# Order of the TensorE program in the steady groups: x1 rows, scatter transpose and gathered-row transposes

### What does this kernel compute?

```python
# graph layer, on layernorm(x)
g_x1 = fusion_att @ x @ W3.T + b3
x1   = x + g_x1 + (no_self_att @ g_x1) @ W4.T + b4
# routed layer, on x1
normed = ln(x1, g1, b1);  scores = sigmoid(normed @ Wr + br)
idx    = top_k(-scores, k=10)                # 10 of the 64 rows of a graph
attn   = softmax(q @ kk.T / sqrt(dh)) @ v @ Wo + bo      # used in the rows idx
mix    = (normed + scores * pooled) @ Wm + bm            # used in all others
h   = x1 + where(idx, attn, mix)
out = x1 + h + gelu(ln(h, g2, b2) @ W1 + bf1) @ W2 + bf2
```

### What was edited?

In the steady calls the x1 rows of `a` move ahead of the transposes of the gathered rows of `b`. The scatter transpose moves from behind the first W3 product (`once_mapped`) to right ahead of those transposes, and writes the free last 128 columns of the bank that they use (`early=True`). Its copy on ScalarE moves to behind the copy of the transposes. The context rows then follow the first W3 product directly. `drain` is unchanged.

```diff
@@ ScalarE, both @@
                             k_take(b, (2,))
                             sel_rows_take(b)
                             sel_take(b)
+                            st_take(b, usual, True)
                         if nxt is not None:
                             t_take(nxt, (0,))
@@
                             u_rows_take(b, 2)
                             ctx_take(b)
-                            st_take(b)
                         if nxt is not None:
                             v3_take(nxt, (0,))
@@ TensorE, both @@
                             keys(b, (2,))
                             gather(b)
                             pooled_rows(b)
-                            gather_t(b)
                         if a is not None:
                             x1_rows(a, nxt is not None)
                         if b is not None:
+                            scatter_t(b, usual, True)
+                            gather_t(b)
+                        if b is not None:
                             picked_queries(b)
@@
                         if nxt is not None:
                             once_mapped(nxt, (0,))
                         if b is not None:
-                            scatter_t(b)
                             context_rows(b)
```

### What did one profiled run look like?

One profiled execution on the slowest core, in us unless ns is written; L12 is line 12 of the kernel. 1 busy time (PEld: TensorE's weight loads), 2 busy tenths in 40 slices (PEclk: granted clock), 3 DMA queues, 4 the chain that ended last, 5 costly groups with the idle time before them and its releaser, 6 DMA issues.

```text
span 1794.1 us, 34282 instructions
## 1 busy us (share of the span) xinstructions
PE 1762.3 (98%) x13365; PEld 1500.9 (84%) x13365; DVE 1134.9 (63%) x2739; ACT 653.8 (36%) x1271; POOL 72.4 (4%) x71
## 2 busy tenths in 40 slices
PE   7999999999999999999988999999999999999999
PEld 5788878788787788787766999999999999999998
DVE  3787878878788787787775544544444444444543
ACT  2555454454544454444543222212222222222221
POOL 3000000000000000000000000000000000000000
PEclk8999999999999999999998999999999999999999
DMA  5101111111111111111312011111110111111010
GB/s 150 60 19 39 57 49 44 36 45 48 56 38 47 43 38 56 38 56 36 124 54 71 19 46 43 53 53 53 53 50 20 35 53 53 53 53 53 31 40 18
DMA packets 66839, 88.84 MB, mean 50 GB/s; under 512 B 12066, under 2 KB 66340, under 8 KB 66788
## 3 DMA queue, kind: packets, MB, share of 16 engines
q1 hardware_dynamic: 64880, 87.63, 14.5%
q0 software_dynamic: 560, 0.29, 0.1%
q10 hardware_dynamic: 1348, 0.21, 0.1%
HBM read 50.37 MB, written 37.75 MB: 49 GB/s over the span
## 4 chain that ended last, share of the span: by engine, by line
PE 92%; ACT 5%; DVE 1%; issue 1%; DMA 1%; SPq 0%; POOL 0%; ACTq 0%; DVEq 0%
PE bank L1420 27%; PE bank L313 22%; PE bank L455 22%; PE bank L1611 3%; PE bank L1515 2%; PE bank L1640 2%; PE bank L1577 2%; PE bank L1588 2%; PE bank L1472 1%; ACT xt_f L656 1%; PE bank L1622 1%; PE bank L301 1%; ACT xt L655 1%; PE bank L1528 1%; ACT kT L728 1%
## 5 line engine op out<-in xcount | busy, mean ns | idle before, releaser
L455 PE MATMUL bank<-w2s,hid 128*128 128x384 f32 x2304 | 437.1, 337 | 2.1 <-issue 2.1
L455 PEld LDWEIGHTS bank<-w2s,hid 128*128 128x128 f32 x2304 | 404.5, 188 | 16.0 <-issue 2.7
L391 ACT ACTIVATE kT<-bank,hb 128x512 f32<-128x512 f32 x192 | 132.2, 689 | 631.0 <-PE bank L313 631.0
L326 DVE CAST hid<-kT 128x512 fp32r<-128x512 f32 x192 | 82.1, 428 | 416.2 <-ACT kT L391 416.2
L313 PE MATMUL bank<-nht,w1s 128*128 128x512 f32 x864 | 216.3, 395 | 0.0
L313 PEld LDWEIGHTS bank<-nht,w1s 128*128 128x128 f32 x864 | 160.6, 188 | 30.5 <-issue 0.6
L313 PE MATMUL bank<-wk,w1s 128*128 128x512 f32 x576 | 149.5, 394 | 0.0
L328 DVE TENSOR_TENSOR hid<-kT,hid 128x512 fp32r<-128x512 f32 x192 | 133.0, 693 | 6.6
L313 PEld LDWEIGHTS bank<-wk,w1s 128*128 128x128 f32 x576 | 106.6, 187 | 17.5
L1420 PE MATMUL bank<-w3t,xt 128*128 128x384 f32 x576 | 116.6, 347 | 0.0
L1420 PEld LDWEIGHTS bank<-w3t,xt 128*128 128x128 f32 x576 | 98.1, 188 | 18.3 <-issue 16.5
(11 more groups left out here) (280 smaller groups left out, 2371.5 us busy)
## 6 DMA issues: line engine op xcount, KB each, us to landing
x_in<-in_x SPq DMA_DIRECT2D x16, 768.0 KB, 4.7
x_scratch<-x SPq DMA_DIRECT2D x16, 768.0 KB, 3.5
hid<-h_scratch SPq DMA_DIRECT2D x16, 768.0 KB, 4.6
x<-x_scratch SPq DMA_DIRECT2D x16, 768.0 KB, 6.2
h_scratch<-y_sb SPq DMA_DIRECT2D x15, 768.0 KB, 3.6
out<-y_sb SPq DMA_DIRECT2D x15, 768.0 KB, 3.6
w_raw<-in_L_ffn_W SPq DMA_DIRECT2D x3, 768.0 KB, 9.0
w_raw<-in_L_ffn_W SPq DMA_DIRECT2D x4, 576.0 KB, 12.3
```

The source lines that it names most:

```text
L326: nc.vector.tensor_copy(HID[0][:, m % R3, :], hid_f[:, m % R3, :]).then_inc(mlp["h_hi"], 1)
L391: nc.scalar.activation(hid_f[:, m % R3, :], bank[4 + m % 2][:, :], ACT.Gelu, bias=hb[:, m:m + 1]).then_inc(mlp["gelu_done"], 1)
L455: mm = nc.tensor.matmul(bank[t][:, 0:D], HID[a][:, k % R3, ts], W2S[b][:, k, :], start=(k == 0 and i == 0), stop=(k == FC - 1 and i == 2))
```

### How fast was the old version?

| | before |
|---|---|
| time, median of 3 runs | 1797.98 us (1796.44 to 1798.53) |
| profiled execution, its own time | 1796.08 us |
| its span | 1794.1 us |
| PE busy | 1762.3 us (98%) |
| DVE busy | 1134.9 us (63%) |
| ACT busy | 653.8 us (36%) |
| chain that ended last | PE 92%, ACT 5%, DVE 1% |
| mean granted TensorE clock | 0.989 of full speed |

### What did the forecast say?

TensorE was taken to bound the kernel (PE busy 98%, 92% of the chain). A stretch of 0.67 + 2.73 + 0.17 + 1.15 = 4.72 us, less 0.17 returned, gave +0.40 a group, +5.6 over 14: 1803.4 us (1799.3 to 1807.0).

### What happened to the run time?

About level: a run takes 0.42% more time than it did.

The kernel became slower: 1804.11 us (median, 1802.64 to 1804.55) against 1796.06 us before in the same comparison, a ratio of 1.0042 with a 95% interval of 1.0029 to 1.0055, or 5 to 10 us. The profiled execution took 1803.91 us, its span is 1801.9 us, and the granted clock is 0.989 as before.

What follows compares the result with a forecast made beforehand.

Steps and rivals of the forecast that it cites:

- The mechanism: Steady groups: x1 ahead of the transposes hides the copy of the gathered rows and uncovers the copy of the transposes.
- the step: Per steady group: net +0.40 us, times 14 groups +5.6 us.
- the 0.67: Pooled rows to the next products without a wait: about 0.67 us, as the gather's four products need.
- 0.17 us in the new place: Scatter transpose ahead of the transposes of the gathered rows: adds 0.17 us to the stretch.
- a trip of 1.15: From the transposes' start to the picked queries: 1.15 us, 0.66 of it idle, as in the last groups.
- 0.17 in the old one: Scatter transpose leaving its old place: returns 0.17 us, the context copy staying covered by the W3 product.
- The predicted +0.40 us a group: Pooled rows to picked queries grows by 0.57 to 4.72 us; the scatter transpose's old place returns 0.17.
- the first wait: Transposes waiting for ScalarE's copy of the gathered rows: about 0.27 us of 0.94, hidden after the change.
- the 0.66 us from the last group: Picked queries waiting for the copy of the transposes: 0.66 us idle, read from the untouched last groups.
- The strongest way to another end: Way to no slower: first wait costs more than 0.27, gain 0.17, about 1796 us; chances same 0.27, faster 0.06.

### Why was the prediction right?

The prediction was a small loss: 0.40 us in each of 14 groups, 5.6 us in all, and a time of 1803.4 us (on the 1797.98 us known then the sum gives 1803.6; the 0.2 has no reason). Measured were 1804.11 us against 1796.06, a ratio of 1.0042 (1.0029 to 1.0055). The mechanism was right and the step was forecast too small: 5.6 us where the traces show 7.6. That the two times lie within 1 us is partly luck: the kernel before came out 1.9 us lower in the later comparison, which happens to make up for a loss forecast about 2 us too small.

**The main cause.** Moving x1 ahead of the transposes of the gathered rows uncovers a trip from TensorE to ScalarE and back. The picked queries need ScalarE's copy of those transposes, and x1, 2.73 us of independent work on TensorE, used to run while the copy was made. Now TensorE sits idle for 0.66 us in each of 14 groups, 9.2 us in all, on the engine that bounds the kernel. Three runs show it. With x1 moved alone the kernel took 1803.89 us, the whole loss. With half of x1 put back behind the transposes the idle time disappeared and the kernel took 1797.15 us, level with the 1796.47 of the kernel before. With one more copy on ScalarE, which made the needed one start 0.37 us later, the idle time grew from 0.66 to 1.04 us and the time to 1811.10 us.

**What x1 hides in its new place was worth little.** The move does cover another wait, that of the transposes for ScalarE's copy of the gathered rows. The prediction priced it at 0.27 us a group, from the 0.94 us between the starts of the pooled rows and the transposes, less the 0.67 between gather and pooled rows. It was 0.18: x1, which waits for nothing there, starts 0.76 us behind the pooled rows. The step that was mis-sized is the 0.67. It is the distance between two sets of products whose weights are 32 columns wide. Where wider weights follow the pooled rows, and no copy is awaited, the distance is 0.76, and the weight loader (PEld) stands idle for 0.62 us by "issue", for nothing that the profile shows. Why it does is not shown. The row to price it by was in the trace of before, in the last group but one:

```profile
899.02 0.83 PE L1562 MATMUL bank<-y_sb,pool_w 128*32 128x384 f32 x8
899.78 2.36 PE L1420 MATMUL bank<-nht,wk 128*128 128x512 f32 x9
```

The weight loader at that point of a steady group, first before (ahead of the transposes), then after (ahead of x1):

```profile
453.31 0.31 PEld L1569 LDWEIGHTS bank<-cst,sel_rows 128*128 128x128 f32 x3 [0.81 <-ACT sel_rows L733]
```

```profile
456.99 0.20 PEld L1515 LDWEIGHTS bank<-SV,TNF 128*64 128x64 f32 x4 [0.62 <-issue]
```

**The scatter transpose.** The prediction took it to cost 0.17 us in the new place, ahead of a trip of 1.15 from the transposes to the picked queries, and to return 0.17 in the old one. The 0.17 + 1.15 came as forecast. The old place returned only 0.12: the first W3 product and the context rows behind it started 1.91 us apart with the transpose between them, and start 1.79 apart without it. First before, then after:

```profile
424.81 1.86 PE L1420 MATMUL bank<-w3t,xt 128*128 128x384 f32 x9
426.51 0.27 PE L1632 MATMUL bank<-cst,scat 128*128 128x128 f32 x1
426.72 2.13 PE L1640 MATMUL bank<-wo,ctxT 128*20 128x384 f32 x24
```

```profile
428.77 1.86 PE L1420 MATMUL bank<-w3t,xt 128*128 128x384 f32 x9
430.56 2.13 PE L1640 MATMUL bank<-wo,ctxT 128*20 128x384 f32 x24
```

Yet no part of the loss comes from this move. Without the transpose ahead of it the trip is 1.21 us (x1 moved alone), so the transpose adds only about 0.11 there, as much as its old place returns. Moved alone, the transpose and its copy left the time at 1796.34 us against 1796.47, so sharing a bank with the gathered rows' transposes has no cost that can be measured here.

**The sum.** The predicted +0.40 us a group, plus 0.09 for the first wait and 0.05 for what the transpose's old place did not return, is the +0.54 that one period shows, from the picked queries of one steady group to those of the next (55.60 to 56.14 us). Times 14 that is 7.6 us, and the ratio gives 7.5. PE's other waits through the attention stages are the same in both traces, and outside the steady groups the two traces differ by about +0.6 us ahead and -0.4 behind.

**The price of the uncovered trip.** The prediction took the 0.66 us from the last group. The other group that runs this order, the last but one, shows 0.80: there ScalarE was still at work on a tile of kT when the transposes ended, and began their copy late. In the steady groups ScalarE is free at that point, so 0.66 was the right one to take, but the prediction gave no reason for taking it. The last group but one, in the trace of before:

```profile
902.09 0.49 PE L1569 MATMUL bank<-cst,sel_rows 128*128 128x128 f32 x3
903.38 2.21 PE L1577 MATMUL bank<-selT,wq 128*128 128x80 f32 x18 [0.80 <-ACT selT L737]
```

```profile
902.18 0.69 ACT L728 ACTIVATE kT<-bank,cols 128x512 f32<-128x512 f32 x1 [2.43 <-PE bank L1420]
902.77 0.47 ACT L737 COPY selT<-bank 128x384 f32<-128x384 f32 x1
```

**The strongest way to another end.** The prediction named one: the first wait, for the copy of the gathered rows, might cost more than 0.27 us, because no weights are loaded ahead while it lasts. In the trace of before the weight loader indeed stood idle for 0.81 us a group at that point. But in the new order it stands idle there too, for 0.62 us, with no semaphore to wait for. Only the difference, near 0.2 us, was due to the copy.

The Trainium skill (Perfetto Trace Analysis, section Optimization Strategy) says to look for gaps on the engine that one is optimizing for, and to find the semaphore behind each and what raises it. This trace agrees in part: the row with 0.66 us of idle time named its cause outright, but the 0.81 us gap of the weight loader, also put down to a copy, was worth only 0.18.

### What carries over to other kernels?

Before work is moved ahead of a wait, ask which wait it covers now. A chain that goes from TensorE to another engine and back needs cover behind each of its TensorE steps; one block of independent work covers one of them, and it belongs behind the step whose wait would be longer (here 0.66 us uncovered against 0.18). Splitting the block to cover both pays only if the cut costs less than the smaller wait; here it cost 0.15 us of the 0.18, and the kernel took 1797.15 us against 1796.47.

An engine's share of the chain that ended last is not what is to be had by taking it off: ACT went from 5% to 1% and the kernel became slower, and with x1 in two halves ACT had the same 1% and the time was that of before. And the best price for a new order is a place in the same trace where that order already runs, with the other engine in the same state: the last group showed the 0.66 us to the hundredth, and the last but one, where ScalarE was busy, 0.80.

### What did the runs show of the hardware?

- A trip from TensorE through ScalarE and back costs 1.15 us from the start of three 128x128 transposes to the first product that needs them: 0.49 for the transposes by the profile's modelled end, 0.04 to the copy's start, 0.48 for the copy of 128x384, and 0.14 from its end to the product. That is with one more transpose right ahead of the three; without it the trip took 1.21.
- Two copies of 0.48 us, one right behind the other on ScalarE, start 0.37 us apart, so the one added here cost less than its recorded length. The Trainium skill (ScalarE: Activation LUTs, section What ACT_TABLE_LOAD costs) says that back-to-back ACTIVATEs overlap by about 93 ns; the trace agrees roughly for these copies, with 0.11 us. It does not for two other copies in a row, whose overlap is nothing (the trace of before; why is not shown):

```profile
426.99 0.47 ACT L680 COPY SV<-bank 64x384 f32<-64x384 f32 x1
427.47 0.47 ACT L681 COPY SV<-bank 64x384 f32<-64x384 f32 x1
```

- The same x1 products take 2.73 us from start to start in one block and 2.88 in two blocks with transposes between them.
